# Cross-attention scores from two-part fp32r stacks of 48 rows, two heads side by side in the array's halves, in place of bf16 stacks of 96 rows

## The chip, the cores and the metric

The kernel runs on the 8 cores of one Trainium2 chip. Each core takes one batch element of its own, and the cores exchange nothing. The time is the device time of the slowest core, in microseconds (us). A profile shows one execution on the slowest core, here core 6.

## The reference

One decoder layer on `x` (512 tokens by 256 channels for each core) with a context of the same shape: gated linear attention with 16 heads of 64, a layer norm, cross-attention with 16 heads of 16 channels, a layer norm, a spectral feed-forward, a layer norm. The change touches the middle part only:

```python
qh = split_heads(q @ W_q + b_q)          # 16 heads of 16 channels
kh = split_heads(k @ W_k + b_k)
vh = split_heads(v @ W_v + b_v)
score = jnp.einsum('bhqd,bhkd->bhqk', qh, kh) / jnp.sqrt(jnp.float32(hd))
attn = jax.nn.softmax(score, axis=-1)
out = jnp.einsum('bhqk,bhkd->bhqd', attn, vh)
return out.transpose(0, 2, 1, 3).reshape(B, T, D) @ W_o + b_o
```

## The kernel before

The program is written by hand, one instruction stream for each engine, and semaphores tie the streams together. Nothing reorders it: on each engine the order is that of the code. Precision comes from splitting numbers: a projection uses a high and a low part of both factors in fp32r and three products (`three`, L416).

The linear attention's own scores (L506, `pair_scores`) are fp32 matmuls over the 64 channels of a head; the two heads of a pair lie in partitions 0 to 63 and 64 to 127, and their matmuls alternate, 128 columns each, 8 of them in two passes each.

The stages, with their times in the profile: loading and splitting weights, with key and value projections of the context (0 to 36 us); eight head pairs of the linear attention (`for p in range(PAIRS)`, 36 to 124 us); output projection, layer norm and query projection (to 140 us); stacking of the queries by DMA (to 145 us); the cross-attention (145 to 212 us); the end.

A score has 16 products only, since a head has 16 channels. To get fp32-like accuracy, each key and each query number is written as three bf16 parts, and six pairs of parts (`TERMS`) are stacked on top of each other: 6 x 16 = 96 rows (`STACK`). SyncE makes the stacks with DMAs from SBUF to SBUF (`stack_term`, L293), one for each term and each half `m` of the heads: for the keys early (65 us), for the queries once they are projected, in two halves of the tokens (`u` = 0, 1).

The cross-attention computes scores twice:

- By query (L679, `scores_by_query`): 128 queries against all 512 keys of a head, one matmul of 512 columns into one PSUM bank of a ring of three (`QUERY_RING`). VectorE reduces the bank to a maximum for each query (`TENSOR_REDUCE`, L1183). There are 64 such units; 20 run ahead (`AHEAD`). After the eight units of a group of four heads the maxima are transposed (L689), negated and split in two by ScalarE (L962) and VectorE (L1189), and two DMAs put them as two more rows under the query stack (`stack_maxima`, L328).
- By key (L708, `scores_by_key`): 128 keys against 256 queries, with rows of ones under the key stack, so the matmul gives score minus maximum (98 rows). Two heads share a bank of a second ring of three (`KEY_RING`), and ScalarE takes the exponential (L975). Then `weigh` (L721) multiplies with the values: four fp32 matmuls in four column strips of the array, each in two passes.

A step is one group of four heads and one tile of 128 keys: 32 steps, eight groups of four. In each, TensorE runs key scores, one query unit, key scores, one query unit, and `weigh` of the step before. `turn_back` (L731) and VectorE's `normalise` (L1198, L1200) come once a group. The query units are used up after step 21.

Of the kernel before, what the change touches and what calls it, by code (L numbers as in the profile page):

```python
# [1 line left out]

# [2 lines left out]

# [7 lines left out]

P = 128
# [3 lines left out]


TERMS = [(0, 0), (1, 0), (2, 0), (0, 1), (1, 1), (0, 2)]
FIRST_TERMS = 3
ALL_TERMS = 16 * len(TERMS)


def decoder_kernel(nc, x, x_turned, ctx_turned, w_kv, w_vg, w_qk, w_out, w_qo, qk_bias, b_v, b_o, w_spec_in, f_bias,
                   consts, dft, out):

# [11 lines left out]
    STACK = len(TERMS) * HD  # L46
    assert (T, C, D, HD) == (512, 256, 64, 16)

    with ExitStack() as stack:
        def sb(name, shape, dt=F32):  # L50
            return stack.enter_context(nc.sbuf_tensor(name, shape, dt))

        def sem(name):
            return stack.enter_context(nc.semaphore(name))


# [14 lines left out]

        qk_col, bqs_col = sb("qk_col", [P, 2, NC]), sb("bqs_col", [P, NC])
# [12 lines left out]

        keys_area = sb("keys_area", [P, H * T // 2])
        ks = keys_area[0:STACK + 2].bitcast(BF16).rearrange("p (h t) -> p h t", h=H)
# [8 lines left out]
        mrow = sb("mrow", [4, 2, 2, HALF], BF16)  # L96


        ARENA = 34 * 256
        arena = sb("arena", [P, ARENA])  # L100
        at = [0]

# [5 lines left out]

        def three_parts():
            return take(3 * T // 2, BF16).rearrange("p (k t) -> p k t", k=3)  # L110


        raw = take(6 * 1024)
        at_tail = at[0]
        parts_k = [three_parts(), three_parts()]
        rests_k = [take(T), take(T)]


        raw_late = arena[:, at[0] - 2 * T:at[0]]
        raw_ctx = xw[:].rearrange("p t c -> p (t c)")  # L120
        at[0] = at_tail
        table = take(3 * NC * C).rearrange("p (s k c) -> p s k c", s=3, k=NC)
        w_spec = take(2 * NC * C).rearrange("p (s k c) -> p s k c", s=2, k=NC)
        mix_whole = w_spec[:, 1].rearrange("p k c -> p (k c)")

# [7 lines left out]
        at[0] = at_tail - NT * P  # L133
        og = take(NT * P).rearrange("p (t n) -> p t n", t=NT)

        at[0] = H * T // 2
        parts_q = [three_parts(), three_parts()]
        assert at[0] <= at_tail - NT * P
        rests_q = [gates[0][:, 2 * m:2 * m + 2, :].rearrange("p a c -> p (a c)") for m in range(2)]

        at[0] = 0
        qs = take(H * T // 2, BF16).rearrange("p (h t) -> p h t", h=H)
        at[0] = at_tail - NT * P
# [4 lines left out]

# [3 lines left out]

# [16 lines left out]
        first_part_k = sem("first_part_k")  # L169
        first_part_q = sem("first_part_q")  # L170
        k_part_ready = sem("k_part_ready")
        q_first_ready = sem("q_first_ready")
        q_part_ready = [sem(f"q_part_ready_{u}") for u in range(2)]
# [37 lines left out]
        def queries_keys(r):  # L211
            return r.rearrange("p (k s c) -> p k s c", k=NC, s=2)

# [8 lines left out]
            VG1: (wvg_hi[:, :, 1], wvg_lo[:, :, 1], k_tiles(keys_area[:, 0:1024]), w_vg[1]),  # L222
# [1057 lines left out]
```

## Time and profile before

| | |
|---|---|
| Time, median of 3 runs | 229.72 us (229.05 to 230.07) |
| Span of the profiled execution | 228.7 us (slowest core; the others 223.2 to 227.4 us) |
| What lies around the span, against the median | 1.0 us |
| TensorE busy | 199.8 us (87%) |
| VectorE busy | 146.2 us (64%) |
| ScalarE busy | 110.6 us (48%) |

The profiled execution has no separate time on record, so its span plus 1.0 us stands for it. Busy shares are means over stages with different limits. The granted clock is given as a share of 2.4 GHz.

### The profile page before, as it was taken

The page shows a single profiled execution, that of the slowest core. Times are in us where ns is not written, and L with a number is a line of the kernel's source. Part 1 is how long each engine was busy: PE and PEld are TensorE (multiplying, and loading weights), DVE is VectorE, ACT ScalarE, POOL GpSimd, SP SyncE. Part 2 cuts the span into 40 slices and gives each one's busy share as a digit, 9 for nine tenths or more (in the row PEclk, how much of TensorE's full clock was granted, in tenths as well). Part 3 has the DMA queues.
Part 4 walks back from the last instruction along what each step waited for, and adds up shares of the span by engine and source line. Part 5 has one row for each costly group of instructions (what it writes and reads, how often), then busy time and mean ns, then how long its engine had stood idle before and what let it go on. Part 6 is the DMA issues. An engine that isn't in the chain of part 4 may idle for free.

```text
span 228.7 us, 3757 instructions; the slowest of 8 cores (223.2 to 228.7 us)
## 1 busy us (share of the span) xinstructions
PE 199.8 (87%) x1436; PEld 142.5 (62%) x1436; DVE 146.2 (64%) x347; ACT 110.6 (48%) x218; POOL 28.3 (12%) x28
## 2 busy tenths in 40 slices
PE   0790699999999999999999988589999999999960
PEld 0580577978797878878989967114444444746750
DVE  1520544889797476676766365699898988362284
ACT  3513944656513544252401347303767677597333
POOL 8300750000047000000000002800000000000000
PEclk9997589999999999999999999855999999999999
DMA  4999921000059902005000002302200000000002
GB/s 148 289 111 269 346 57 44 1 3 1 0 142 127 101 3 73 19 3 229 0 4 0 0 0 58 83 1 70 72 0 1 4 4 5 1 0 3 0 0 92
DMA packets 8481, 13.51 MB, mean 59 GB/s; under 512 B 1168, under 2 KB 5968, under 8 KB 8208
## 3 DMA queue, kind: packets, MB, share of 16 engines
q1 hardware_dynamic: 8192, 13.01, 21.5%
q0 software_dynamic: 128, 0.26, 2.0%
q8 instruction: 11, 0.18, 0.3%
q14 instruction: 6, 0.05, 0.1%
q10 hardware_dynamic: 144, 0.00, 0.0%
HBM read 9.57 MB, written 0.52 MB: 44 GB/s over the span
## 4 chain that ended last, share of the span: by engine, by line
PE 70%; DVE 12%; DMA 9%; SPq 2%; ACT 2%; issue 2%; ACTq 1%; DVEq 0%
PE ps_PJ L416 18%; PE ps_OA L721 8%; DMA arena<-in_w_qk 8%; PE ps_T L708 5%; PE ps_S L679 4%; PE ps_T L416 4%; PE ps_S L506 4%; DVE rowmax L1183 3%; PE ps_OB L546 3%; PE ps_OA L546 3%; PE ps_PJ L585 2%; PE ps_PJ L708 2%; PE ps_S L416 2%; DVE state L1045 2%; PE ps_PJ L679 2%
## 5 line engine op out<-in xcount | busy, mean ns | idle before, releaser
L1183 DVE TENSOR_REDUCE rowmax<-ps_S 128x1 f32<-128x512 f32 x43 | 28.3, 685 | 5.8 <-PE ps_S L679 5.2
L975 ACT ACTIVATE arena<-ps_T 128x512 f32<-128x512 f32 x43 | 24.8, 595 | 9.4 <-PE ps_T L708 9.3
L679 PE MATMUL ps_S<-keys_area,arena 96*128 96x512 bf16 x43 | 19.1, 451 | 3.8 <-DMA arena<-arena 2.6
L721 PE MATMUL ps_OA<-arena,v 128*32 128x256 f32 x256 | 20.4, 391 | 0.2 <-ACT arena L967 0.2
L708 PE MATMUL ps_T<-arena,keys_area 98*128 98x256 bf16 x86 | 16.8, 284 | 0.0
L846 ACT ACTIVATE arena<-ps_PJ 128x512 f32<-128x512 f32 x16 | 9.6, 598 | 14.0 <-PE ps_PJ L416 14.0
L1032 DVE SCALAR_TENSOR_TENSOR arena<-arena 128x512 f32<-128x512 f32 x16 | 11.1, 692 | 7.1 <-ACT arena L847 6.9
L1183 DVE TENSOR_REDUCE rowmax<-ps_PJ 128x1 f32<-128x512 f32 x21 | 14.4, 686 | 1.3 <-PE ps_PJ L679 0.8
L975 ACT ACTIVATE arena<-ps_PJ 128x512 f32<-128x512 f32 x21 | 12.5, 596 | 3.5 <-PE ps_PJ L708 3.5
L416 PE MATMUL ps_PJ<-ta_hi,wqk_hi 128*128 128x512 f32 x32 | 14.1, 442 | 0.0
L859 ACT ACTIVATE arena<-ps_T 128x384 f32<-128x384 f32 x8 | 3.9, 493 | 18.6 <-PE ps_T L513 18.6
L416 PE MATMUL ps_T<-wvg_hi,ta_hi 128*128 128x512 f32 x12 | 5.8, 486 | 7.7 <-ACT gates L854 7.7
L416 PE MATMUL ps_PJ<-ta_hi,wqk_lo 128*128 128x512 f32 x32 | 12.6, 394 | 0.0
L416 PE MATMUL ps_PJ<-ta_lo,wqk_hi 128*128 128x512 f32 x32 | 12.6, 393 | 0.0
L708 PEld LDWEIGHTS ps_T<-arena,keys_area 98*128 98x128 bf16 x86 | 7.7, 101 | 7.6 <-issue 5.8
L1053 DVE TENSOR_TENSOR arena<-ps_S,ident_mask 128x512 f32<-128x512 f32 x16 | 10.3, 684 | 3.2 <-PE ps_S L506 3.2
L378 POOL MEMSET keys_area<- 2x8192 bf16 x1 | 6.9, 6919 | 33.8 <-DVE wqk_lo L1026 33.8
L721 PEld LDWEIGHTS ps_OA<-arena,v 128*32 128x32 f32 x256 | 5.1, 107 | 9.5 <-issue 8.2
L679 PEld LDWEIGHTS ps_S<-keys_area,arena 96*128 96x128 bf16 x43 | 4.3, 102 | 9.9 <-DVE rowmax L1183 5.9
L853 ACT ACTIVATE v<-ps_PJ 128x256 f32<-128x256 f32 x10 | 3.8, 385 | 13.5 <-PE ps_PJ L416 13.5
L416 PE MATMUL ps_PJ<-wvg_hi,ta_hi 128*128 128x512 f32 x20 | 8.7, 435 | 1.7 <-DVE arena L1032 1.7
L384 POOL TENSOR_TENSOR gates<-gates,arena 128x256 f32<-128x256 f32 x2 | 1.3, 668 | 68.7 <-ACT gates L937 68.5
(228 smaller groups left out, 510.3 us busy)
## 6 DMA issues: line engine op xcount, KB each, us to landing
keys_area<-arena SPq DMA_DIRECT2D x12, 128.0 KB, 5.5
arena<-arena SPq DMA_DIRECT2D x24, 64.0 KB, 2.5
arena<-in_w_qk SPq DMA_DIRECT2D x1, 1024.0 KB, 17.3
keys_area<-in_w_vg SPq DMA_DIRECT2D x2, 512.0 KB, 18.5
keys_area<-in_w_qk SPq DMA_DIRECT2D x1, 1024.0 KB, 19.7
arena<-in_w_out SPq DMA_DIRECT2D x2, 512.0 KB, 3.8
arena<-in_dft SPq DMA_DIRECT2D x1, 768.0 KB, 4.9
xw<-in_ctx_turned SPq DMA_DIRECT2D x2, 256.0 KB, 4.2
```

Of the source, the lines that this page charges most:

```text
L378: pool.memset(ks[STACK:STACK + 2], 1.0).then_inc(filled, 1)
L416: last = pe.matmul(out, lhs[i], rhs[j], start=start and n == 0, stop=stop and n == 2, skip_group_check=True)
L506: last = pe.matmul(ps[SB[h]][:, ch], k1[hd, p % 2, ch], q1[hd, p % 2, ch], start=True, stop=True)
L546: last = pe.matmul(o[:, h * V1:(h + 1) * V1], sT[:, h, ch], v1[:, (p // 2) % 2, c, 2 * (p % 2) + h, :], start=(c == 0 and h == 0), stop=Tr ...
L679: pe.matmul(ps[bank][:], qs[0:STACK, h, t * P:(t + 1) * P], ks[0:STACK, h, :], start=True, stop=True).then_inc(full_dve[bank], 1)
L708: last = pe.matmul(ps[bank][:, e * HALF:(e + 1) * HALF], ks[0:STACK + 2, h, kt * P:(kt + 1) * P], qs[0:STACK + 2, h, u * HALF:(u + 1) * HA ...
L721: last = pe.matmul(ps[OA][32 * j:32 * j + 32, 0:HALF], v2[:, kt, 4 * (grp % 4) + j, :], probs[:, n % 2, j, :], start=(kt == 0), stop=(kt = ...
L846: act.activation(e_part[:, side, :], ps[PJ[side]][:], ACT.Exp)
L975: act.activation(probs[:, n % 2, 2 * jj:2 * jj + 2, :], ps[bank][:].rearrange("p (h t) -> p h t", h=2), ACT.Exp).then_inc(evacuated[bank], 1)
L1032: dve.scalar_tensor_tensor(dst, e_part[:, side, :], 1.0, r_part[:, side, :], ALU.min, ALU.add).then_inc(evacuated[PJ[side]], 1)
L1053: dve.tensor_tensor(sT[:, h, :].rearrange("p (c t) -> p c t", c=NT), ps[SB[h]][:].rearrange("p (c t) -> p c t", c=NT), causal.unsqueeze(1) ...
L1183: dve.tensor_reduce(dst, ps[bank][:], X, ALU.max).then_inc(evacuated[bank], 1)
```

## The change

Keys and queries are written as two fp32r parts, and three pairs of parts are stacked: 48 rows. The heads are split in two sides `m`, even heads in partitions 0 to 63 and odd ones in 64 to 127, and their matmuls are issued in pairs, one in the upper and one in the lower half of the array's rows. The stacks lie in the buffers of the projection weights (`wqk_hi`, `wqk_lo`), so the key stacks are made when the last projection has been read. The bf16 parts, GpSimd's share in making them, and ScalarE's second activation for each are gone; the low part is one operation of VectorE. The scale of the scores is applied in the exponential.

```diff
-TERMS = [(0, 0), (1, 0), (2, 0), (0, 1), (1, 1), (0, 2)]
+TERMS = [(0, 0), (1, 0), (0, 1)]
+    SIDES, PER_SIDE, ROWS = 2, H // 2, P // 2
-        UNITS = NG * 8
-        AHEAD = 20
-        MAXIMA_AFTER = {8 * grp + 10: grp for grp in range(NG)}
+        UNITS = NG * 4
+        AHEAD = 10
+        MAXIMA_AFTER = {4 * grp + 5: grp for grp in range(NG)}
...
+            sp.wait_ge(elu_halves, 2 * PAIRS)
+            sp.wait_ge(key_low, SIDES)
+            for m in range(SIDES):
+                for n, (part, _query_part) in enumerate(TERMS):
+                    stack_term(n, part, m, slice(0, T), ks, keys_stacked[m])
...
-                    sp.dma_start(qs[row:row + 1, 4 * g:4 * g + 4, u * HALF:(u + 1) * HALF], mrow[:, grp % 2, part, :]
-                                 ).then_inc(mrow_landed[grp % 2], 16)
+                    for m in range(SIDES):
+                        row = m * ROWS + STACK + part
+                        sp.dma_start(qs[row:row + 1, 2 * g:2 * g + 2, u * HALF:(u + 1) * HALF].bitcast(F32),
+                                     mrow[2 * m:2 * m + 2, grp % 2, part, :].bitcast(F32)
+                                     ).then_inc(mrow_landed[grp % 2], 16)
...
-                if i % (2 * H) in (0, H):
-                    m = h // 8
-                    if u == 0:
-                        pe.wait_ge(keys_stacked[m], ALL_TERMS)
-                    pe.wait_ge(queries_stacked[u][m], ALL_TERMS)
-                bank = QUERY_RING[i % 3]
-                claim(bank)
-                pe.matmul(ps[bank][:], qs[0:STACK, h, t * P:(t + 1) * P], ks[0:STACK, h, :],
+                if i % (2 * PER_SIDE) == 0:
+                    for m in range(SIDES):
+                        if u == 0:
+                            pe.wait_ge(keys_stacked[m], ALL_TERMS + 16)
+                        pe.wait_ge(queries_stacked[u][m], ALL_TERMS)
+                banks = [QUERY_RING[(2 * i + m) % 3] for m in range(SIDES)]
+                for bank in banks:
+                    claim(bank)
+                for m, bank in enumerate(banks):
+                    rows = rows_of(m, STACK)
+                    pe.matmul(ps[bank][:], qs[rows, j, t * P:(t + 1) * P], ks[rows, j, :],
...
+                banks = [KEY_RING[(2 * n + m) % 3] for m in range(SIDES)]
+                for bank in banks:
+                    claim(bank)
+                for jj in range(2):
+                    for m, bank in enumerate(banks):
+                        rows = rows_of(m, STACK + 2)
...
-                act.activation(parts_k[m][:, 0, :], ps[bank][:], ACT.Identity, bias=bk_col[:, m:m + 1])
-                act.activation(rests_k[m], ps[bank][:], ACT.Identity, bias=bk_col[:, m:m + 1]).then_inc(first_part_k, 1)
-                act.drain().then_inc(evacuated[bank], 1)
+                act.activation(parts[:, 0, m, :], ps[bank][:], ACT.Identity, bias=bk_col[:, m:m + 1]).then_inc(key_high, 1)
-            act.activation(bqs_col[:], bq_col, ACT.Copy, scale=QUERY_SCALE)
```

In the cross-attention TensorE's order changes as follows, shown for one plain step and its neighbours. The names are output bank and operands; the number after x counts like instructions in a row. Before:

```order
L721 MATMUL ps_OA<-arena,v 32x256 x4
L731 MATMUL ps_OB<-ident_mask,arena 128x128 x2
L708 MATMUL ps_T<-arena,keys_area 128x256 x2
L679 MATMUL ps_S<-keys_area,arena 128x512
L708 MATMUL ps_PJ<-arena,keys_area 128x256 x2
L679 MATMUL ps_S<-keys_area,arena 128x512
L721 MATMUL ps_OA<-arena,v 32x256 x4
```

After, from the maxima's transposes of step 3 of a group on (L538 is the key score, L512 the query unit, L520 the maxima, L553 `weigh`):

```order
L512 MATMUL ps_S<-wqk_hi,wqk_lo 128x512 x2
L520 MATMUL ps_OB<-ident_mask,rowmax 4x128 x2
L553 MATMUL ps_OA<-arena,v 32x256 x4
L538 MATMUL ps_T<-wqk_lo,wqk_hi 128x256 x4
L512 MATMUL ps_PJ<-wqk_hi,wqk_lo 128x512
L512 MATMUL ps_S<-wqk_hi,wqk_lo 128x512
L553 MATMUL ps_OA<-arena,v 32x256 x4
```

The two query units stand together now, behind all four key scores, and each pair waits for both of its banks before either matmul is issued.

On SyncE's queue the query stacks and the maxima stand in this order before:

```order
L293 DMA arena<-arena 16x8x256 x2
L328 DMA arena<-mrow 1x4x256 [waits mrow_first]
L328 DMA arena<-mrow 1x4x256 [waits mrow_ready]
L293 DMA arena<-arena 16x8x256 [waits q_first_ready]
L293 DMA arena<-arena 16x8x256 x2
L293 DMA arena<-arena 16x8x256 [waits q_part_ready_1]
L293 DMA arena<-arena 16x8x256 x2
```

And after:

```order
L209 DMA wqk_lo<-parts 16x8x256 [waits query_high] x2
L209 DMA wqk_lo<-parts 16x8x256 [waits query_low]
L209 DMA wqk_lo<-parts 16x8x256 [waits query_high] x2
L209 DMA wqk_lo<-parts 16x8x256 [waits query_low]
L245 DMA wqk_lo<-mrow 1x2x256 [waits mrow_first]
L245 DMA wqk_lo<-mrow 1x2x256
L245 DMA wqk_lo<-mrow 1x2x256 [waits mrow_ready]
L245 DMA wqk_lo<-mrow 1x2x256
```

A query stack is three transfers instead of six for each side and half, of the same shape with numbers twice as wide; the maxima take four transfers a group instead of two.

## Rows read from the trace of the kernel before

**Rows 1.** Stretches: length, busy PE, PEld, DVE, ACT, POOL, PE clock, DMA, GB/s.

```profile
20.00:30.00 10.00, 5.14 (x12) 4.09 (x13) 4.57 (x5) 7.24 (x13) 5.76 (x4) 0.52 0.84 304
150.00:160.00 10.00, 9.28 (x27) 3.21 (x26) 9.51 (x18) 2.54 (x5) 0.00 (x0) 0.50 0.16 40
200.00:210.00 10.00, 9.79 (x105) 4.66 (x102) 5.78 (x24) 9.30 (x21) 0.00 (x0) 1.00 0.01 2
```

**Rows 2.** Chain that ended last, one group of steps: start, length, what.

```profile
170.44 0.57 PE ps_OA L721 x8
171.01 0.33 PE ps_T L708 x2
171.34 0.22 PE ps_S L679
...
171.99 0.57 PE ps_OA L721 x8
...
174.11 0.37 PE ps_OB L731 x2
...
176.47 0.22 PE ps_OB L689 x2
...
177.12 0.57 PE ps_OA L721 x8
```

**Rows 3.** Timeline of VectorE in that group.

```profile
171.09 0.40 DVE L1189 SCALAR_TENSOR_TENSOR mrow<-ps_OB,mrow 4x256 bf16<-4x256 f32 x1
171.73 1.29 DVE L1183 TENSOR_REDUCE rowmax<-ps_S 128x1 f32<-128x512 f32 x2 [0.24 <-PE ps_S L679]
...
173.75 0.68 DVE L1183 TENSOR_REDUCE rowmax<-ps_S 128x1 f32<-128x512 f32 x1
174.51 0.21 DVE L1198 RECIPROCAL rsum<-ps_OB 128x8 f32<-128x8 f32 x1
...
174.97 0.68 DVE L1183 TENSOR_REDUCE rowmax<-ps_S 128x1 f32<-128x512 f32 x1
```

**Rows 4.** Line 506 in the chain, its first place.

```profile
36.08 1.09 PE ps_S L506 x16
```

**Rows 5.** Timeline from the first query unit to the first key scores.

```profile
144.82 0.59 PE L679 MATMUL ps_S<-keys_area,arena 96*128 96x512 bf16 x2 [2.56 <-DMA arena<-arena]
145.24 1.29 DVE L1183 TENSOR_REDUCE rowmax<-ps_S 128x1 f32<-128x512 f32 x2 [3.00 <-PE ps_S L679]
145.99 0.39 PE L679 MATMUL ps_S<-keys_area,arena 96*128 96x512 bf16 x1 [0.35 <-DVE rowmax L1183]
151.00 0.63 PE L679 MATMUL ps_PJ<-keys_area,arena 96*128 96x512 bf16 x1
156.86 0.63 PE L708 MATMUL ps_T<-arena,keys_area 98*128 98x256 bf16 x2
```

**Rows 6.** Chain from the first query part to the last transfer of side 0.

```profile
138.39 0.48 ACT arena L935
...
142.06 2.52 DMA arena<-arena
```

**Rows 7.** A stretch of the key stacks, and the query stacks' first full one (columns of rows 1).

```profile
75.00:76.00 1.00, 1.00 (x5) 0.78 (x5) 0.83 (x2) 0.60 (x2) 0.00 (x0) 1.00 1.17 122
140.00:140.50 0.50, 0.35 (x3) 0.23 (x2) 0.45 (x2) 0.39 (x2) 0.00 (x0) 1.00 0.50 128
```

**Rows 8.** Chain: the last projection of the linear attention, and a pair's beginning before, during and after the key stacks.

```profile
68.94 1.09 PE ps_S L506 x16
...
80.19 1.09 PE ps_S L506 x16
...
91.45 2.88 PE ps_PJ L416 x24
...
109.05 1.58 PE ps_PJ L416 x6
```

**Rows 9.** Timeline of the start.

```profile
23.26 0.68 ACT L870 ACTIVATE arena<-ps_S,qk_col 128x512 f32<-128x512 f32 x1
24.17 0.37 ACT L853 ACTIVATE v<-ps_T 128x256 f32<-128x256 f32 x1
24.86 0.80 PE L416 MATMUL ps_T<-wvg_hi,ta_hi 128*128 128x512 f32 x1 [7.75 <-ACT gates L854]
27.72 1.41 DVE L1026 TENSOR_TENSOR wvg_lo<-keys_area,wvg_hi 128x1024 fp32r<-128x1024 f32 x1 [2.62 <-ACT wvg_hi L841]
```

More of the change, by code:

```diff
@@ L168, in decoder_kernel @@
         x_landed = sem("x_landed")
[L169 to L173, printed above, removed]
+        key_high = sem("key_high")
+        key_low = sem("key_low")
+        query_high = sem("query_high")
+        query_low = sem("query_low")
         keys_stacked = [sem(f"keys_stacked_{m}") for m in range(2)]
@@ L289, in _, with stack_term @@
             sp.dma_start(land[:], x).then_inc(x_landed, 16)
-            def stack_term(n, parts, part, dst, landed):
-                sp.dma_start(dst[n * HD:(n + 1) * HD], parts[:, part]
+            def stack_term(n, part, m, ts, dst, landed):
+                row = m * ROWS + n * HD
+                sp.dma_start(dst[row:row + HD, :, ts].bitcast(F32), parts[:, part, m, ts].bitcast(F32)
                              ).then_inc(landed, 16)
-            sp.wait_ge(k_part_ready, 2)
+            wait_split(VG1)
             load(OUT0)
@@ L302, in _ @@
             wait_split(QK1)
-            for m in range(2):
-                for n, (part, _query_part) in enumerate(TERMS):
-                    stack_term(n, parts_k[m], part, ks[:, 8 * m:8 * m + 8], keys_stacked[m])
             wait_split(OUT1)
@@ L719, in weigh @@
                     sums_use[grp] = uses[OA]
-                for j in range(4):
-                    last = pe.matmul(ps[OA][32 * j:32 * j + 32, 0:HALF], v2[:, kt, 4 * (grp % 4) + j, :],
-                                     probs[:, n % 2, j, :], start=(kt == 0), stop=(kt == NT - 1), skip_group_check=True)
+                for jj in range(2):
+                    for m in range(SIDES):
+                        j = 2 * jj + m
+                        last = pe.matmul(ps[OA][32 * j:32 * j + 32, 0:HALF], v2[:, kt, 4 * (grp % 4) + j, :],
+                                         probs[:, n % 2, 2 * m + jj, :], start=(kt == 0), stop=(kt == NT - 1),
+                                         skip_group_check=True)
                 if kt == NT - 1:
@@ L773, in _ @@
                 if kt == 0:
-                    pe.wait_ge(mrow_landed[grp % 2], 32 * (grp // 2 + 1))
-                for jj in range(2):
-                    scores_by_key(n, jj)
-                    query_unit(AHEAD + 2 * n + jj)
-                    if jj == 1 and n > 0:
-                        weigh(n - 1)
+                    pe.wait_ge(mrow_landed[grp % 2], 64 * (grp // 2 + 1))
+                scores_by_key(n)
+                query_unit(AHEAD + n)
+                if n > 0:
+                    weigh(n - 1)
                 if n in TURN_STEPS:
@@ L1124, in _ @@
             split(VG1)
+            dve.wait_ge(cols_landed, 16)
+            for m, bank in enumerate(SB):
+                dve.wait_ge(key_high, m + 1)
+                after(dve.scalar_tensor_tensor(parts[:, 1, m, :], ps[bank][:], bk_col[:, m:m + 1],
+                                               parts[:, 0, m, :].bitcast(F32), ALU.add, ALU.subtract))
+                dve.sem_inc(evacuated[bank], 1)
+                dve.sem_inc(key_low, 1)
             dve.wait_ge(filled, 2)
@@ L1205, in _ @@
             for n, (grp, kt) in enumerate(STEPS):
-                for jj in range(2):
-                    query_unit(AHEAD + 2 * n + jj)
+                query_unit(AHEAD + n)
                 if n in TURN_STEPS:
```

169 lines of the change are left out of this document (69 added, 100 removed).

## The prediction

> **What bounds the kernel now.** I read the totals first: TensorE is busy 87% of 228.7 us, VectorE 64%, so the kernel looks like TensorE's. Then the stretches [rows 1], since the change works in one stage. From 150 to 160 us VectorE is busy 9.51 of 10 us while TensorE has half its clock (0.50, the 1.2 GHz level): 20 query units run ahead there, and their reductions set the pace. At 200 to 210 us, with no query units left, ScalarE has 9.30 of 10 us.
>
> Between the two the chain is all TensorE [rows 2]. A plain step takes 171.99 - 170.44 = 1.55 us: `weigh` 0.57, key scores 0.33 (0.11 of it passes at the switch from `weigh`), query unit 0.22, key scores and query unit again 0.22 each. A group of four steps takes 177.12 - 170.44 = 6.68 us; the rest is the maxima (0.22) and `turn_back` (0.37). So what the change takes from TensorE can be had, but only until VectorE is reached. From [rows 3]: reductions follow each other at 1.29 - 0.68 = 0.61 us, the split of the maxima takes 171.73 - 171.09 = 0.64 us of VectorE, `normalise` 174.97 - 174.51 = 0.46. A group costs it at least 8 x 0.61 + 0.64 + 0.46 = 5.98 us. **The ceiling of the gain is 0.70 us a group**, whatever the array does.
>
> **The change, part by part.**
>
> *The loop.* TensorE issues the two matmuls of a pair to different row halves. No row shows fp32r so, but [rows 4] are fp32 matmuls of 64 rows that alternate between the halves: 16 passes in 1.09 us, 0.068 each. I take a pass of 128 fp32 columns as 0.107 us, at two cycles a column, since `weigh`'s 0.57 us for two passes of 256 columns in parallel strips is 2 x 0.213 and a switch. So a pair took 0.136 us where one after the other would be 0.21: halves overlap, with a loss of 0.03 us a pair. The two query units of a pair lie between 0.22 us (one unit's time [rows 2]) and 0.44 (both). I take 0.235, and 2 x 0.136 = 0.27 us for the four key scores: the row nearest in kind overlaps. TensorE's plain step becomes 0.11 + 0.27 + 0.235 + 0.57 = 1.19 us, just under VectorE's 2 x 0.61 = 1.22. With the maxima it is 1.41, and VectorE waits 0.19. A group: 5.98 + 0.19 = 6.17 us, 0.51 less. Query units accompany steps 0 to 21, 5.5 groups: **-2.8 us**. Bounds: -3.9 (the ceiling), and +1.6 where nothing overlaps (rival 2).
>
> The Trainium skill says in "TensorE: Matmul & The Clock Gate", Part 3, that matmuls in different row groups run together at about 4 ns for each further tile. By that the four key scores would be 0.22 us instead of the row's 0.27, VectorE would wait 0.14 instead of 0.19, and the loop term would be -3.1.
>
> *The units ahead.* A pair claims both banks before it issues, from a ring of three, so one reduction is left as cover while it fills. In [rows 5] a reduction that starts at 145.24 ends 0.68 later at 145.92, TensorE starts at 145.99 (0.07), and its result comes after 0.39 us at full clock, 0.63 at half. A pair's cycle is 0.68 + 0.07 + 0.39 = 1.14 us at full clock, hidden under 1.22 of reductions, but 1.38 at half, which is not. TensorE got 0.50 here before, with denser work, so I take half. The tenth pair is issued 0.63 + 8 x 1.38 + 0.75 = 12.4 us after the first; the split of the maxima adds 0.5 (0.64 less the idle time it falls in), the pair itself 0.43: key scores after 13.3 us, against 156.86 - 144.82 = 12.0 now. **+1.3 us.** Bounds: 0 at full clock, +2.5 if the first maxima, with two more transfers of 0.6 us to issue, come another 1.2 us late. Behind them wait TensorE's first key scores, and behind those all further query units.
>
> *The query stacks.* The first unit waits for 6 transfers of side 0 now, and will wait for 6 of both sides. Number and issue times stay: the same activation releases the first [rows 6], at 138.9, and the low part (one VectorE operation of 0.4 us) is ready before its turn. But each holds 128 KB, not 64: the shape in the order is the same, the numbers are twice as wide. Key stacks, 128 KB each, ran at 122 GB/s with the DMA engines full (1.17 in 1 us), query stacks at 128 in their first full stretch, from 140.0 [rows 7]. So 6 x 131,072 bytes take 6.3 us, to 146.3. Today's sixth is issued at 142.06 and lands after 2.52 us; 1.1 of that is from issue to first bytes (138.9 to 140.0), 0.5 its bytes, 0.9 the rest. The last lands at 147.2 instead of 144.6. I take **+2.4 us**; bounds 0 (issues, not engines, set it) and +3.
>
> *The key stacks* move behind the last projection, which ends at 110.6 us: 6 x 256 KB at 122 GB/s is 13 us, done by 125, needed at 138.4 by ScalarE, which reuses the buffer of the parts. They cost nothing; without these 13 us of margin they would cost what they are late. Nor do they slow the pairs: with the stacks running a pair takes 80.19 - 68.94 = 11.25 us, without 91.45 - 80.19 = 11.26 [rows 8].
>
> *The start.* TensorE waits 7.75 us for ScalarE's `gates` [rows 9]. One activation and the scaled bias leave that queue: 24.17 - 23.26 = 0.91 us. TensorE is near half clock there (0.52 [rows 1]); if the clock rises at the same moment as before, half is lost. **-0.7 us**, between -0.45 and -0.9. VectorE gets two operations of 0.7 us there; it waits 2.62 us just before. GpSimd's work on the parts is off the chain.
>
> *The end of the loop.* Steps 22 to 31 are ScalarE's [rows 1]. Cheaper key scores don't help, and the double claim ties a step to the first exponential of the step before, with `weigh` in between: about 1.17 us, against 0.57 + 0.33 + 0.22 = 1.12 now. **+0.4 us**, 0 to +0.8.
>
> Sum: -2.8 + 1.3 + 2.4 - 0.7 + 0.4 = **+0.6 us** against the profiled execution, 228.7 us of span and 1.0 around it, which is the median of 229.72. Predicted: 230.3 us.
>
> **The rivals.**
>
> 1. *The stacks are not late.* Six issues at 0.6 us pace 64 KB transfers to about 107 GB/s, and side 1 goes to other partitions. For: the engines moved 304 GB/s from memory in another stretch [rows 1]. Against: 122 GB/s with the engines full. Then 230.3 - 2.4 = 227.9 us; chance 0.15. The Trainium skill in "DMA: Bandwidth & Descriptors", "Where 436 GB/s comes from", binds SBUF to SBUF by the fabric alone, at 435 GB/s, which would make this rival true; the 122 of the trace is against it.
> 2. *The halves don't overlap* in fp32r. A step is 0.11 + 0.47 + 0.44 + 0.57 = 1.59 us plus fp32r's own overhead, say 1.62: 0.3 us a group more than now, +4.4 against my loop term; ahead, a cold pair takes 0.43 more, 8 times: +3.4. Together 238 us. It decides where a pair of key scores takes more than 0.18 us. Against it: the 0.068 us a pass. Chance 0.13.
> 3. *The clock* stays at half longer, as TensorE works less densely. A step then takes 2.1 us instead of 1.4: five more such steps are +3.5, 233.8 us. Against: at half clock a step fills TensorE, as now when its clock rose. Chance 0.10.
> 4. *The units ahead cost nothing*, at full clock, and the loop reaches its ceiling: -1.3 - 1.1, 227.9 us. Chance 0.14.
> 5. *The maxima's transfers are late*, four issues a group behind stacks of 3 us: 1.2 us for the first group, 0.8 for the second, 232.3 us. Chance 0.08.
>
> **How the numbers follow.** My forecast has 0.40, with a range of its own from 229.0 to 231.6. A measurement can tell about 0.5% from no change, here 228.6 to 230.9. Rivals 1 and 4 lie below (0.29), rivals 2, 3 and 5 above (0.31); of the forecast 0.01 lies below and 0.07 above. Faster 0.30, same 0.32, slower 0.38. The range leaves out rival 2 and a little below: 227.0 to 234.0.
>
> **What would show it.** The first query unit 1.7 us later than 144.8 (2.4 less 0.7), DMA engines full ahead of it. First key scores 13.3 us behind it, VectorE waiting 0.17 us for each pair. A group of steps at 6.2 us with VectorE over 95% busy, 0.27 us for four key scores. Exponentials near 1.2 us a step at the end. Steps of 1.6 us would say that the halves don't overlap, a first unit at 144 us that the bytes were free. Either makes the prediction wrong.

## The result

The changed kernel takes **243.07 us** (241.62 to 244.75, 4 runs) against 229.5 us (229.05 to 230.07, 4 runs) of the kernel before: ratio 1.0546, 95% interval 1.0495 to 1.0598. The forecast of 230.3 us, with a range to 234.0, was wrong. Slow executions, in which one die's cores ran over 1% longer than the other's at a lower clock, or which took over 1.5% more than the fastest (here the one of 244.75 us), stay in the medians but are left out of the ratios, and fill_after, single_claim and half_bytes, where all executions but one are slow, get no ratio. The profiled execution is the one of 241.62 us; its slowest core is core 3, and the cores differ more than before. Two of them, span and mean granted clock:

```profile
core 3: 239.8 us, clock 0.894
core 5: 232.6 us, clock 0.932
```

Before, a core took 223.2 to 228.7 us. Split at three instructions that both kernels have, the two profiled executions compare so:

| us | mean of 8 cores, before | after | slowest core, before (6) | after (3) |
|---|---|---|---|---|
| to the first query unit | 142.0 | 143.7 | 144.8 | 146.0 |
| to the first key scores ("units ahead") | 12.1 | 16.2 | 12.0 | 16.2 |
| to the last key scores ("loop") | 52.4 | 55.5 | 52.5 | 58.1 |
| to the end | 19.4 | 19.6 | 19.4 | 19.6 |

So the slowest core lost 4.2 us in the units ahead and 5.6 in the loop. The stretches of core 3 (columns as in [rows 1]) show both:

```profile
150.00:160.00 10.00, 5.25 (x15) 1.99 (x14) 8.05 (x13) 0.37 (x1) 0.00 (x0) 0.50 0.00 1
165.00:175.00 10.00, 10.00 (x68) 3.90 (x66) 6.25 (x12) 5.58 (x12) 0.00 (x0) 0.50 0.23 42
190.00:200.00 10.00, 9.74 (x96) 4.57 (x93) 9.09 (x19) 7.31 (x17) 0.00 (x0) 1.00 0.01 4
```

From 150 to 160 us neither engine is full now: VectorE has 8.05 us of 10, before 9.51, and TensorE 5.25, before 9.28. From 165 to 175 TensorE is busy without a gap and its clock stays at 0.50. Before, the clock was back 2.4 to 5.0 us behind the first key scores, depending on the core. Now it takes 5.9 and 6.0 us on cores 1 and 5 (loop 52.1 us), 12.9 on cores 0 and 2 (54.4), and 20.5 to 23.4 on cores 3, 4, 6 and 7 (57.1 to 58.1). From 190 to 200 us, at full clock, TensorE is still the fuller engine (9.74 of 10 us); VectorE, with 9.09, comes near its ceiling without reaching it.

**The stacks.** The chain that ended last, from the first query part to the first pairs (start, length, what):

```profile
136.69 0.48 ACT parts L724
...
140.31 5.30 DMA wqk_lo<-parts
145.96 0.78 PE ps_S L512
146.76 0.70 DVE rowmax L942
147.60 0.77 PE ps_PJ L512
```

From the first part to the first unit it is 145.96 - 136.69 = 9.27 us, where [rows 6, 5] give 144.82 - 138.39 = 6.43: 2.84 more.

**The units ahead.** VectorE, TensorE and its weight loads for one pair, and last a weight load of the kernel before in the same stage:

```profile
148.40 0.69 DVE L942 TENSOR_REDUCE rowmax<-ps_PJ 128x1 f32<-128x512 f32 x1 [0.35 <-PE ps_PJ L512]
149.00 0.68 DVE L942 TENSOR_REDUCE rowmax<-ps_S 128x1 f32<-128x512 f32 x1
149.24 0.28 PEld L512 LDWEIGHTS ps_PJ<-wqk_hi,wqk_lo 48*128 48x128 f32 x1
149.23 0.76 PE L512 MATMUL ps_S<-wqk_hi,wqk_lo 48*128 48x512 f32 x1 [0.84 <-DVE rowmax L942]
150.03 0.69 DVE L942 TENSOR_REDUCE rowmax<-ps_S 128x1 f32<-128x512 f32 x1 [0.35 <-PE ps_S L512]
```

```profile
151.96 0.10 PEld L679 LDWEIGHTS ps_S<-keys_area,arena 96*128 96x128 bf16 x1 [0.49 <-DVE rowmax L1183]
```

The reduction that frees the second bank begins at 148.40, TensorE starts at 149.23, and the next reduction can begin at 150.03. A pair's cycle is 150.03 - 148.40 = 1.63 us, not 1.38. In both kernels the weights are loaded only behind the wait for the banks, but an fp32r load takes 0.28 us where the bf16 one took 0.10. The Trainium skill, in "TensorE: Matmul & The Clock Gate", Part 2, gives the time of a load in ns as its columns divided by 1.2, which is 0.107 us for 128; the bf16 row agrees, the fp32r one is 2.6 times that.

**The loop.** At half clock (from 165 us, upper fence) and at full clock (a group, lower fence):

```profile
165.04 1.01 PE ps_OA L553 x8
166.05 0.51 PE ps_T L538
...
166.77 0.42 PE ps_S L512
167.20 1.01 PE ps_OA L553 x8
```

```profile
190.54 0.58 PE ps_OA L553 x8
...
192.40 0.57 PE ps_OA L553 x8
192.97 0.43 PE ps_T L538 x4
193.41 0.13 issue
193.53 0.47 PE ps_PJ L512
...
195.35 0.23 PE ps_S L512
195.58 0.58 PE ps_OA L553 x8
...
196.63 0.33 PE ps_S L512 x2
196.96 0.57 PE ps_OA L553 x8
```

A step takes 167.20 - 165.04 = 2.16 us at half clock. At full clock a group takes 196.96 - 190.54 = 6.42 us, against 6.68 [rows 2] and the 6.17 forecast; all of it but 0.13 us ("issue", where nothing in the profile is waited for) is TensorE's own work.

### The profile page after: what moved, and what is told of

The parts are those of the page before. It is cut to its first block, busy times and chain, and to the rows that moved or that the text cites. A ratio compares the mean times of both kernels' runs of the same rounds, so it can differ in the third digit from the quotient of the medians.

```text
span 239.8 us, 3796 instructions; the slowest of 8 cores (232.4 to 239.8 us)
## 1 busy us (share of the span) xinstructions
PE 203.8 (85%) x1436; PEld 145.3 (61%) x1436; DVE 147.1 (61%) x347; ACT 107.3 (45%) x211; POOL 10.3 (4%) x16
## 4 chain that ended last, share of the span: by engine, by line
PE 68%; DVE 13%; DMA 9%; issue 4%; ACT 3%; SPq 2%; ACTq 0%; DVEq 0%
PE ps_PJ L291 17%; PE ps_OA L553 8%; DMA arena<-in_w_qk 7%; PE ps_T L538 5%; PE ps_S L512 4%; DVE rowmax L942 4%; PE ps_T L291 4%; PE ps_S L364 4%; PE ps_OB L398 3%; PE ps_OA L398 3%; PE ps_PJ L431 2%; DMA wqk_lo<-parts 2%; PE ps_S L291 2%; PE ps_PJ L538 2%; DVE state L813 2%
## 5 line engine op out<-in xcount | busy, mean ns | idle before, releaser
L512 PE MATMUL ps_S<-wqk_hi,wqk_lo 48*128 48x512 f32 x43 | 19.7, 613 | 10.3 <-DMA wqk_lo<-parts 5.4
L553 PE MATMUL ps_OA<-arena,v 128*32 128x256 f32 x256 | 24.4, 459 | 0.3 <-ACT arena L747 0.3
L538 PE MATMUL ps_T<-wqk_lo,wqk_hi 50*128 50x256 f32 x86 | 18.9, 382 | 0.2 <-ACT arena L754 0.2
L538 PEld LDWEIGHTS ps_T<-wqk_lo,wqk_hi 50*128 50x128 f32 x86 | 11.6, 225 | 9.2 <-issue 9.1
L512 PEld LDWEIGHTS ps_S<-wqk_hi,wqk_lo 48*128 48x128 f32 x43 | 8.5, 259 | 13.9 <-issue 13.7
L512 PE MATMUL ps_PJ<-wqk_hi,wqk_lo 48*128 48x512 f32 x21 | 12.7, 604 | 2.7 <-DVE rowmax L942 2.5
L802 DVE SCALAR_TENSOR_TENSOR arena<-arena 128x512 f32<-128x512 f32 x16 | 11.1, 692 | 6.0 <-ACT arena L654 5.8
L538 PE MATMUL ps_PJ<-wqk_lo,wqk_hi 50*128 50x256 f32 x42 | 12.1, 374 | 0.7 <-ACT arena L754 0.7
L743 ACT ACTIVATE mrow<-ps_OB 4x256 fp32r<-4x256 f32 x8 | 2.9, 361 | 18.6 <-PE ps_OB L520 18.6
L538 PEld LDWEIGHTS ps_PJ<-wqk_lo,wqk_hi 50*128 50x128 f32 x42 | 7.4, 220 | 5.6 <-issue 5.6
L553 PEld LDWEIGHTS ps_OA<-arena,v 128*32 128x32 f32 x256 | 5.5, 117 | 8.7 <-issue 7.0
```

The source lines that it names most:

```text
L512: pe.matmul(ps[bank][:], qs[rows, j, t * P:(t + 1) * P], ks[rows, j, :], start=True, stop=True).then_inc(full_dve[bank], 1)
L538: last = pe.matmul(ps[bank][:, jj * HALF:(jj + 1) * HALF], ks[rows, 2 * g + jj, kt * P:(kt + 1) * P], qs[rows, 2 * g + jj, u * HALF:(u + 1 ...
L553: last = pe.matmul(ps[OA][32 * j:32 * j + 32, 0:HALF], v2[:, kt, 4 * (grp % 4) + j, :], probs[:, n % 2, 2 * m + jj, :], start=(kt == 0), s ...
L802: dve.scalar_tensor_tensor(dst, e_part[:, side, :], 1.0, r_part[:, side, :], ALU.min, ALU.add).then_inc(evacuated[PJ[side]], 1)
```

## The experiments

The stage lengths below are those of the table, over the eight cores of each kernel's profiled execution.

### Filler: does the clock explain the loop?

Filler matmuls write to a free bank; `fill(k)` issues k of them. In the changed kernel 24 stand in the wait for the stacks and 2 behind each pair ahead, in the kernel before 10 and 1:

```diff
+            def fill(count):
+                for _ in range(count):
+                    pe.matmul(ps[T0][:], ta_hi[:, 0, 0:P], ta_hi[:, 0, :], start=True, stop=True, skip_group_check=True)
+            evacuated_last(T0)
+            fill(24)
             for i in range(AHEAD):
                 query_unit(i)
+                fill(2)
```

> The change as it is, and TensorE gets work without a reader to hold its clock: 24 matmuls of 512 columns into a free bank while it waits for the query stacks, 2 more behind each of the ten pairs of query units that run ahead. Theory A (most of the loss is the clock, which stays at half for up to 24 us of the loop and makes the pairs ahead take 1.64 us each): granted clock near 1.00 from 140 us on, pairs ahead at 1.2 to 1.3 us, the loop's groups at 6.4 us from the first, and 243 us falls to 231 to 235 us. Theory B (the double claim and the waits cost the time, at any clock): still above 239 us.

> The same in the kernel before: 10 matmuls of filler in the wait for the stacks, 1 behind each of the 20 units ahead. Theory A: before, the clock came back some 3 us after the first key scores, so only about 3 us can be had: 226 to 229 us. The units ahead stay at 0.6 us each (VectorE), so nothing is gained there. If it gains as much as the changed kernel does, the clock does not explain the difference between the two.

fill_after took 238.91 us (237.87 to 241.91, 6 runs), between the two theories' ranges. Cores 0 and 2 held full clock throughout: units ahead 13.8 us, loop 50.7. On the others it fell all the same, between 155 and 163 us. Core 3 had it back when its loop began, and that loop took 50.7 us too; those of the other five took 52.1 to 57.1. fill_before took 229.05 us, ratio 0.997 (0.9937 to 1.0003), at full clock on all cores: units ahead 11.9, loop 51.8. At full clock, then, the changed loop is 1.1 us shorter than the old one, but the units ahead are 1.9 us longer. Of core 3's loop of 58.1 us in the changed kernel, 58.1 - 50.7 = 7.4 us are clock.

### Claims: what is the longer cycle of a pair?

```diff
-                for bank in banks:
-                    claim(bank)
-                    last_units[bank] = uses[bank]
                 for m, bank in enumerate(banks):
+                    claim(bank)
+                    last_units[bank] = uses[bank]
                     rows = rows_of(m, STACK)
```

> The change, but each query matmul waits for its own bank only, right ahead of it, instead of both waiting for both. Theory A says that the pairs ahead wait in the order claim, weights, matmul, reduction (1.64 us a pair, 16.3 us in all), and that a bank's worth of cover restores VectorE's 1.21 us: first key scores 12 to 13 us behind the first unit, 239 to 240 us; the clock may come back earlier or not. Rival (half clock alone sets the 1.64): no change, 243 us.

> The kernel before, with the claims of the change alone: at every even query unit TensorE waits for the banks of this unit and the next. Theory A: the units ahead lose their cover at half clock and take about 1.4 to 1.6 us a pair instead of 1.21: 2 to 4 us more, 232 to 234 us, more if the sparser work also keeps the clock down in the loop. Rival: the 1.64 us a pair comes from fp32r weights or the array's halves, and this kernel stays at 229.5 to 230.5.

In double_claim_before both banks are claimed at every even unit of the kernel before. With single claims the changed kernel's units ahead took 13.4 us instead of 16.2, on all cores; with double claims the old kernel's took 14.6 to 15.0 instead of 12.0, and the whole 235.24 us, ratio 1.0269 (1.0211 to 1.0327), 1.2 above the expected range. Its chain shows the same cycle in bf16:

```profile
147.00 0.70 DVE rowmax L1185
147.70 0.14 issue
147.84 0.60 PE ps_S L681
148.46 0.70 DVE rowmax L1185
```

A pair takes 148.46 - 147.00 = 1.46 us there, against 1.63 in fp32r; the weight load accounts for the difference (0.28 - 0.10). In single_claim the weight loads still wait for VectorE, but VectorE no longer waits for TensorE:

```profile
149.32 0.28 PEld L511 LDWEIGHTS ps_S<-wqk_hi,wqk_lo 48*128 48x128 f32 x1 [0.32 <-DVE rowmax L941]
149.79 1.27 DVE L941 TENSOR_REDUCE rowmax<-ps_S 128x1 f32<-128x512 f32 x2
150.98 0.68 DVE L941 TENSOR_REDUCE rowmax<-ps_PJ 128x1 f32<-128x512 f32 x1
```

So 2.8 of the 4.2 us are the double claim. The other 1.4 are not the pace of the units: the reductions follow each other at 0.60 us (two from 149.79 to 150.98), as before. The traces put 0.4 us at the first unit, whose reduction starts 0.80 us behind it instead of 0.41 (the clock had already fallen, before it had not). VectorE has a gap of 0.4 at the first maxima, and 0.6 lies between the last reductions and the first key scores, where the maxima's transposes now come behind the last pair. The loop of single_claim still took 52.8 to 57.4 us; its clock came back 9 to 23 us behind the first key scores. Median 239.16 us (234.0 to 254.12, 5 runs).

The double claim costs something in the loop of the old kernel too. On cores 0, 4 and 5 of double_claim_before the clock is back 2.5 to 2.6 us behind the first key scores and the loop takes 52.1 us; on the other five it takes 6.9 to 10.0 us, and the loop 54.1 to 55.5. A stretch of core 2, its slowest:

```profile
164.00:166.00 2.00, 2.00 (x12) 0.50 (x10) 1.38 (x2) 1.03 (x2) 0.00 (x0) 0.50 0.33 84
```

This is the old loop, bf16 in 96 to 98 rows: TensorE is busy throughout and stays at half clock. Sparser work ahead of the loop is thus enough to make the clock late, by up to 5 us; denser work ahead, as in single_claim, did not bring it back early in the changed kernel.

### Halves and density: is a busy TensorE enough?

All scores in the half of partitions 0 to 63 (the odd heads' scores are left out, even ones stand in their place; the expectation below calls this half the lower one), and one filler ahead of each query pair of the loop:

```diff
-            return slice(m * ROWS, m * ROWS + n)
+            return slice(0, n)
```

```diff
+                if i >= AHEAD:
+                    pe.matmul(ps[banks[0]][:], ta_hi[:, 0, 0:P], ta_hi[:, 0, :], start=True, stop=True,
+                              skip_group_check=True)
```

> The change with all score matmuls in the lower half of the array's rows (the odd heads' scores are left out, those of the even heads computed twice): same number, size, claims and order, but no two can overlap. It prices the overlap and asks what keeps the clock at half in the loop. Theory A (matmuls that run side by side leave TensorE's columns too idle to win the clock back): here the clock rises 3 to 5 us after the first key scores on every core, as before, although claims and waits are those of the change; steps at full clock take about 1.9 us (0.45 more), the whole about 241 to 246 us. Theory B (the clock comes back at a moment that has nothing to do with the halves, only with waits and with weigh in every step): rises stay spread from 5 to 24 us, and the time is 248 us or more.

> The change with one matmul of 512 columns without a reader, in all 128 rows, ahead of each pair of query units inside the loop (22 in all). It costs TensorE about 0.3 us a step at full clock. Theory A: with it the clock rises 3 to 6 us after the first key scores on every core, and since half clock costs about 0.7 us a step the slowest core is 1 to 4 us faster than with the change (238 to 242 us). Theory B: rises as late as with the change, and 4 to 8 us slower (247 to 251 us).

They took 276.77 us (ratio 1.2047, 1.1977 to 1.2116) and 277.13 us (1.2048, 1.199 to 1.2106), far above both theories of either. In both the clock stayed at half for 79 to 84 us behind the first key scores, of loops of 91 to 95 us, on all cores. One_half, a stretch and a step:

```profile
190.00:200.00 10.00, 10.00 (x46) 5.03 (x46) 5.03 (x10) 3.98 (x8) 0.00 (x0) 0.50 0.00 0
```

```profile
187.30 1.01 PE ps_OA L553 x8
188.31 0.51 PE ps_T L538
188.82 0.21 PE ps_PJ L538
189.03 0.21 PE ps_T L538
189.25 0.21 PE ps_PJ L538
189.46 0.85 PE ps_S L512 x2
190.31 1.01 PE ps_OA L553 x8
```

Four key scores take 1.15 us there instead of 0.72, the two query units 0.85 instead of 0.43. That is what the halves save, and rival 2 is out: they overlap. The Trainium skill's 4 ns for a further tile ("TensorE: Matmul & The Clock Gate", Part 3) agrees with the trace of the changed kernel: the two starts of most pairs lie 3 to 5 ns apart on core 3, and never more than 36.

Loop_fill was meant to win the clock back by denser work, and it did not. TensorE's timeline and its weight loads:

```profile
186.35 0.29 PEld L541 LDWEIGHTS ps_T<-wqk_lo,wqk_hi 50*128 50x128 f32 x1 [0.81 <-issue]
187.08 0.79 PE L511 MATMUL ps_S<-ta_hi 128*128 128x512 f32 x1
187.80 0.79 PE L515 MATMUL ps_S<-wqk_hi,wqk_lo 48*128 48x512 f32 x2
188.52 1.08 PE L556 MATMUL ps_OA<-arena,v 128*32 128x256 f32 x8
187.80 0.29 PEld L515 LDWEIGHTS ps_S<-wqk_hi,wqk_lo 48*128 48x128 f32 x2 [0.44 <-issue]
```

Filler, query pair and key scores follow each other at 0.72 us (187.80 - 187.08) though their columns take 0.43: the rest is a weight load of 0.29 us that nothing hides, and the busy time includes it. The same skill page, in Part 1, holds that the throttle is the default and activity releases it; by the busy row it would have come back here, and for about 80 us it did not.

### Bursts: which work wins the clock back?

Between the last unit ahead and the first key scores of the changed kernel: 24 fillers of 128 rows, 24 pairs of 64 rows in the two halves, 24 of 64 rows in the upper half alone, or 12 in the form of `weigh`. The pairs:

```diff
+            evacuated_last(T0, T1)
+            for _ in range(24):
+                for rows, bank in ((slice(0, 64), T0), (slice(64, 128), T1)):
+                    pe.matmul(ps[bank][:], ta_hi[rows, 0, 0:P], ta_hi[rows, 0, :], start=True, stop=True, skip_group_check=True)
             for n, (grp, kt) in enumerate(STEPS):
```

> The changed kernel with one edit: 24 filler matmuls (128 rows, 512 columns, fp32r, into a free bank) between the last unit ahead and the first key scores, so 11 us of unbroken TensorE work at half clock, and nothing else. All cores enter it at half clock. Theory W (the clock comes back behind any stretch of unbroken TensorE work, and the loop's own work is the exception because of what it is made of): the clock rises within about 6 us of the filler's start on all 8 cores, as it did behind the dense projections at 23 us, and the loop behind it takes 50.1 to 50.7 us. Theory S (in this part of the run the clock is held down for a reason outside the core's own stream, for instance by what the other cores draw): no rise within the 11 us, and a loop of 52 to 58 us as without it.

> The same place, with 24 pairs of filler matmuls (64 rows, 512 columns, fp32r, the two of a pair in the array's two row halves, as the changed kernel's scores are). Theory H (matmuls of half the rows do not win the clock back, even in pairs): no rise in the 11 us, where the full-row filler rises. Theory W: as the full-row filler, a rise within about 6 us and a loop of 50.1 to 50.7 us.

> The same place, with 24 filler matmuls of 64 rows in the upper half alone. Theory H in its other form (only the share of the rows in use counts): no rise here, while the pairs do rise; this would explain why the loop with all scores in the upper half never had its full clock. Theory W: a rise within about 6 us as with the others; then it is something else in the loop that holds it down.

> The same place, with 12 fillers in the form of weigh: four fp32 matmuls of 256 columns in four strips of 32 array columns, 1.01 us each at half clock, 12 us in all. Theory V (weigh is what does not count, and it is nearly half of each step in the loop): no rise in the 12 us, and a loop as without them. Theory W: a rise within about 6 us, and a loop of 50.1 to 50.7 us.

| | clock back, us behind the burst's start | loop, us |
|---|---|---|
| 128 rows | 2.3 to 3.4 on all 8 cores | 50.6 to 50.7 |
| pairs of 64 rows | 2.2 to 5.4 (core 5: fell again, 15.1) | 50.6 (52.0) |
| strips, as `weigh` | 2.5 to 5.2 (cores 3 and 7: fell again, 15.4 and 22.2) | 50.7 (52.0, 54.2) |
| 64 rows, upper half | on no core in its 10.6 us; 16.2 to 30.7 | 53.2 to 58.2 |

Two stretches of the pairs, then two of the upper half alone, each inside its burst, on core 0 of its kernel:

```profile
160.00:162.00 2.00, 2.00 (x11) 1.51 (x12) 0.95 (x2) 0.37 (x1) 0.00 (x0) 0.50 0.61 77
164.00:166.00 2.00, 2.00 (x22) 1.65 (x20) 0.00 (x0) 0.00 (x0) 0.00 (x0) 1.00 0.00 0
```

```profile
159.00:161.00 2.00, 2.00 (x6) 1.59 (x5) 0.00 (x0) 0.00 (x0) 0.00 (x0) 0.50 0.00 1
163.00:165.00 2.00, 2.00 (x6) 1.51 (x6) 0.00 (x0) 0.00 (x0) 0.00 (x0) 0.50 0.00 0
```

TensorE is busy 2.00 us of 2 in all four. Of the four bursts, the three that use all 128 rows brought the clock back within them, whether one matmul or two filled the rows; the one in 64 rows did not. So in this part of the run nothing outside the core holds the clock down, and neither fp32r nor work in the form of `weigh` does by itself. The changed loop has in common with one_half and loop_fill that part of its busy time is no work of the whole array: a weight load of 0.28 us in front of the key scores in each step of 2.16 us, 48 to 50 of each 64 rows in use. That this is the reason is not shown: the old loop of double_claim_before stayed at half clock for up to 10 us without fp32r loads and in 96 to 98 rows. Where the clock was up when the loop began and stayed up, the loop took 50.6 to 50.7 us. There is one execution of each: 243.89, 243.64, 248.31 and 241.44 us, since the bursts lengthen the time ahead of the loop by 6 to 9 us.

### Half the bytes

The first six query transfers carry 128 tokens instead of 256, 64 KB as before; the scores of the other 128 are made from old contents, so they are left out.

> The change with the first six query transfers cut to 64 KB each: the second 128 tokens of the first half are left out of the stack. Same number of issues. If the bytes set the wait (122 GB/s), the first query unit comes 6.4 us behind the first query part, as before, instead of 9.3; if it is the issues, or the wait for the second side's low part, 8.5 or more. The time falls by about as much, 1 to 3 us.

```profile
137.29 0.84 ACT L724 ACTIVATE parts<-ps_PJ,qk_col 128x256 fp32r<-128x256 f32 x2 [0.84 <-PE ps_PJ L291]
143.77 0.79 PE L512 MATMUL ps_S<-wqk_hi,wqk_lo 48*128 48x512 f32 x2 [2.64 <-DMA wqk_lo<-parts]
```

From the first part to the first unit it is 143.77 - 137.29 = 6.48 us, close to the 6.43 of the kernel before. Over the eight cores it is 6.4 to 6.6 us, against 9.0 to 9.3 in the changed kernel and 6.4 to 6.8 before: the 2.84 us were the bytes. In the changed kernel the engines moved 117 to 126 GB/s in each microsecond from 140 to 143 us. The two executions took 234.04 and 241.36 us.

### Both causes taken away

> The change with single claims for the query units and the filler of fill_after (24 in the wait, 2 behind each pair ahead). It asks what the change is worth with neither the double claim nor, if it holds, the half clock: units ahead at 12.0 to 12.5 us, loop 50.5 us on cores that keep full clock, slowest core 228 to 230, time 230 to 234 us. If the clock falls all the same on some cores, 235 to 239 us.

Single claims and filler together: median 232.67 us (4 runs, three of them 231.91 to 233.08; ratio 1.0109, 1.0055 to 1.0164), inside the range. Seven cores held full clock, with 12.8 us of units ahead and a loop of 50.1. Core 5 did not, and with 13.5 and 52.8 it was the slowest. 10.4 of the 13.6 us are back. What is left holds the stacks' 2.84 us.

### The start

The trace of before shows TensorE waiting 7.75 us for ScalarE's `gates` [rows 9]. Three kernels move ScalarE's first instructions, in the kernel before unless said otherwise:

```diff
-            for n in range(CTX0, BELOW_PAIRS):
+            for n in range(CTX0, QK0):
                 split(n)
+            act.wait_ge(filled, 6)
+            values_gate(0, 0, TB)
+            values_gate(0, 1, TB)
             act.wait_ge(cols_landed, 16)
             first_of_keys(0)
+            first_of_keys(1)
             act.activation(bqs_col[:], bq_col, ACT.Copy, scale=QUERY_SCALE)
+            split(QK0)
```

> The kernel before with ScalarE's first two values_gate, and its activations for the key parts, ahead of its split of w_qk instead of behind it. In the trace of before ScalarE stands still from 15 to 20.87 us until w_qk has landed, and TensorE waits 7.75 us, until 24.86, for the first gates. Moved, the gates run when their matmuls are done, and TensorE does its next twelve matmuls from about 19.5 us; then it waits for VectorE's low part of w_qk, done at 25.1, where today its next projections begin at 30.3. Theory G (the wait sets the start): the pairs begin 3 to 5 us earlier and the kernel takes 225 to 227 us. Theory D (the start hangs on the transfers from memory anyway): VG1's low part or the split of w_qk sets it, the pairs begin at most 1 us earlier, 228.7 to 229.7 us.

> The same with the filler of fill_before, 10 matmuls in the wait for the stacks and one behind each unit ahead. Theory G and a clock kept up: 0.3 to 0.7 us below gates_early, as fill_before was below before.

> The changed kernel with single claims and filler (232.67 us as single_fill) and the same move of ScalarE's first gates. The changed kernel waited 3.51 us there, not 7.75. If the two causes named account for the loss, what is left against gates_early_fill is 2.8 us of stacks and 0.9 of units ahead, less 1.7 of the loop: 1.5 to 2.5 us slower than gates_early_fill, 228 to 230 us. If a third cause is left in it, it stays above 231.5.

None gained. In the kernel before the move lost about 1%, 233.25 us (ratio 1.0139, 1.0081 to 1.0197) and 232.73 (1.0084, 1.0041 to 1.0127), where 225 to 229.7 had been put. In the changed kernel it took 233.02 us (1.0137, 1.0083 to 1.0191), no different from single_fill's 232.67. ScalarE, VectorE and TensorE in gates_early:

```profile
22.15 0.39 ACT L853 ACTIVATE v<-ps_T 128x256 f32<-128x256 f32 x1 [1.84 <-PE ps_T L416]
...
25.58 1.89 ACT L841 ACTIVATE wqk_hi<-arena 128x2048 fp32r<-128x2048 f32 x1
```

```profile
27.51 3.00 DVE L1028 TENSOR_TENSOR wqk_lo<-arena,wqk_hi 128x2048 fp32r<-128x2048 f32 x1 [9.71 <-ACT wqk_hi L841]
30.56 0.79 PE L416 MATMUL ps_PJ<-ta_hi,wqk_hi 128*128 128x512 f32 x1 [5.29 <-DVE wqk_lo L1028]
```

The second gate comes only at 22.15, and behind it and the key parts the split of w_qk starts at 25.58 instead of 20.87. TensorE waits for its low part instead of the gates. The changed kernel, with the clock up and single claims, took 232.16 to 233.94 us in its four executions that enter the ratio, the old one in the same order 230.26 to 233.03 in seven. Their medians, 233.0 and 231.1, lie 1.8 us apart, inside the 1.5 to 2.5 us of the expectation; both lie above their expected ranges, so a time above 231.5 shows no third cause. In the changed kernel the slowest core was again one that lost its clock (13.6 and 52.7).

Two more orders keep the split close to where its transfer ends. gates_split_fill takes one gate ahead of it and the second right behind; gates_first_fill takes both behind it, ahead of the key parts:

```diff
             for n, (g, t) in enumerate(EARLY):
                 if n == 1:
-                    first_of_keys(1)
+                    split(QK0)
                 if n == 2:
                     split(VG1)
+                if n == 3:
+                    first_of_keys(0)
+                    first_of_keys(1)
+                    act.activation(bqs_col[:], bq_col, ACT.Copy, scale=QUERY_SCALE)
```

> The kernel before with the filler of fill_before, and on ScalarE the first values_gate alone ahead of the split of w_qk, the second right behind the split, then the split of VG1 and the key parts later. If the start is set by TensorE's twelve matmuls waiting for the gates (24.86 us in before, 5.5 us long) and the split of w_qk keeps its place at 21 us, the projections on w_qk begin 2 to 4 us earlier and the kernel takes 225.5 to 228 us. If VectorE's low part of w_qk (done at 25.1 us in before, 30.4 in gates_early) or the landing of the transfers sets it, 228.5 to 229.5.

> The smaller step: the split of w_qk stays first, the first two values_gate come right behind it, ahead of the key parts; filler as in fill_before. TensorE's twelve matmuls start 1.5 us earlier: 227.5 to 228.5 us by the wait for the gates, 228.5 to 229.5 if the transfers set the start.

**227.88 us** (227.57 to 228.89, 11 runs), ratio 0.9904 (0.9874 to 0.9934), and 228.35 us (227.33 to 228.87), ratio 0.9913 (0.9876 to 0.9949). Both beat the kernel before and the changed one; fill_before, with the same filler and the old order, took 229.05, so the order is worth 1.2 and 0.7 us. The pairs begin at 33.45 us on the slowest core of gates_split_fill, where [rows 4] say 36.08. But over eight cores they begin at 31.9 us on average, against 32.4 in fill_before and 33.0 in the kernel before, which have the same start. So executions differ by as much as the order is worth, and that the wait for the gates is what was won is not shown.

## Why the prediction was wrong

- **The step that failed: the clock**, rival 3, with a chance of 0.10 and a price of +3.5 us. Its argument was that "at half clock a step fills TensorE, as now when its clock rose". The forecast itself held nothing for it. The first half is true (10.00 of 10 us busy), but the clock's return does not follow from it: on core 3 TensorE was busy for 22.45 of the 22.80 us from 162.2 to 185 us and stayed at half clock throughout. In the kernel before, the clock had risen ahead of the first `weigh` on six of eight cores and 0.5 and 1.4 us behind its start on the others, so it was no precedent for whole steps at half clock. The loop's 58.1 us on the slowest core and 55.5 on the mean core, against 50.7 at full clock, make 7.4 and 4.8 us of clock. Net of what the loop gained and of the old loop's own time at half clock, the loop lost 5.6 and 3.1 us.
- **The units ahead** were mis-sized: +1.3 forecast, bound +2.5, measured +4.2. The mechanism, the double claim at half clock, was right, and single_claim and double_claim_before show its share: 2.8 us. The bound of 0 at full clock was wrong: cores 0 and 2 of fill_after, at full clock, took 13.8 us against fill_before's 11.9, so rival 4 is out. The cycle of 1.38 us took the result time of a bf16 unit, 0.63 us. For fp32r it is 0.80, since the weight load of 0.28 comes behind the wait, and another 0.08 lies between reduction and matmul. Over eight cycles 0.25 each is 2.0 of the missing 2.9 us.
- **The loop** at full clock: -2.8 and +0.4 at its end, together -2.4, were forecast; fill_after against fill_before has 50.7 - 51.8 = -1.1, and -1.7 with single claims. A query pair can take the 0.235 us that I took (0.23 at 195.35), but it also takes 0.33 (196.63) and, behind a wait of 0.13, 0.47 (193.53), and the four key scores take 0.43 us or more from the end of `weigh`, not 0.38. So TensorE sets the group of 6.42 us, not VectorE, which is busy 9.09 of 10 us and not over 95%. The end of the loop was mis-sized beyond its bound of +0.8: from the first `weigh` to the 22nd fill_after takes 33.1 us (core 0) against fill_before's 34.5, and from there to the last 18.3 against 17.1, which is +1.3 us where +0.4 was forecast.
- **The query stacks**: +2.4 forecast, +2.84 measured, and half_bytes shows that it is the bytes. Rival 1 is out. The row of 128 GB/s that the estimate used has the engines busy for 0.50 of its stretch [rows 7], so it was no full stretch; the 122 of the key stacks, with full engines, was the right one. The key stacks were hidden, as forecast: pairs still took 11.27 us.
- **The start**: the mean core's first unit came 143.7 - 142.0 = 1.7 us later, of which 2.84 are the stacks: -1.1 for the start, forecast -0.7. That is agreement only in part by merit: the split of w_qk begins between 16.4 and 20.9 us on the cores of the kernel before, and two executions with the same start, before and fill_before, differ by 0.6 us in where the pairs begin on average.

The steps add up for the slowest core: 1.2 + 4.2 + 5.6 + 0.2 = 11.2 us, against 239.8 - 228.7 = 11.1. The three executions without a trace were 1.0 to 3.1 us longer still. Rival 3 was put as an alternative to the term of the units ahead, where both came together, and they are tied: in double_claim_before sparser work ahead of the loop made the clock late on five cores. Rival 5 is out: TensorE's waits of the changed kernel have none for the maxima's transfers.

What stays open is why the clock of the changed loop comes back after 5.9 us on some cores and 23.4 on others. That the exposed weight loads are the reason fits loop_fill, but no kernel with the loads hidden was run, and double_claim_before shows up to 10 us at half clock without them.

## What to carry to other kernels

A TensorE that shows 100% busy at half clock need not recover soon: here it took 23.4 us in the changed loop, 10.0 in the old one behind a sparser stage, and about 80 in one_half and loop_fill. So give a late clock a term of its own. Read how much of the busy time is weight loads behind a wait or a change of shape. Price a claim of two banks out of a ring of three as a full round trip, with the new type's weight load in it and not the old one's. Within a stage that is sparse by nature, filler can keep the clock up for the dense stage behind it, though not surely: it held on two of eight cores in fill_after and on seven in single_fill. And before moving an instruction ahead on an in-order engine, look at what the one that it passes is waited for by.

## What the runs showed of the hardware

- A weight load of 128 columns took 0.10 to 0.15 us in bf16; in fp32r 0.28 to 0.33 at half clock and 0.18 at full clock.
- In one execution each, 64-row fp32r matmuls in one half did not bring the clock back in 10.6 us of unbroken work, on any of 8 cores; the same in both halves did in 2.2 to 5.4 us on all 8, on one of which it fell again.
- With TensorE busy 2.00 of 2 us, the clock of a bf16 loop stayed at half until 10.0 us behind its first key scores (double_claim_before, core 2).
- Transfers of 128 KB from SBUF to 16 partitions of SBUF moved 117 to 126 GB/s in a microsecond with the 16 engines full; with 64 KB each (half_bytes) it was 66 to 129 GB/s, with the engines busy for 0.25 to 0.50 of the time.
